# Reordering the work around a 16-state scan: GpSimd's diagonals, the output accumulation, the keys' mean squares, the skip term and the FFN scales

**Trace summary.** The page is one execution under the profiler, slowest core; times in us unless marked ns, Lnnn a source line. Parts: engine busy times, 40 slices in busy tenths (PEclk is TensorE's granted clock), DMA queues, the critical chain, the costliest instruction groups (busy, mean ns, idle before and its releaser), DMA issues.

```text
span 108.3 us, 1970 instructions; the slowest of 8 cores (105.2 to 108.3 us)
## 1 busy us (share of the span) xinstructions
PE 94.5 (87%) x728; PEld 78.8 (73%) x728; DVE 63.7 (59%) x133; ACT 60.3 (56%) x146; POOL 48.1 (44%) x65
## 2 busy tenths in 40 slices
PE   5999998894999796993999879938899999999990
PEld 4877586764997685892999869926798866676870
DVE  1019588993776799978587320595184268824301
ACT  1337899994499999508756343402976133515310
POOL 8101998089987999899996000340000010000000
PEclk9999999999999999999589999999999999999999
DMA  2979914799999999610000000000000000000001
GB/s 27 306 161 316 318 42 70 244 297 282 326 308 323 307 295 364 257 70 5 0 0 0 0 6 0 0 0 0 6 6 0 0 0 0 0 0 0 0 0 48
DMA packets 3080, 11.87 MB, mean 110 GB/s; under 512 B 488, under 2 KB 1016, under 8 KB 2688
## 3 DMA queue, kind: packets, MB, share of 16 engines
q1 hardware_dynamic: 2768, 11.41, 35.0%
q10 hardware_dynamic: 304, 0.35, 1.0%
HBM read 11.62 MB, written 0.14 MB: 109 GB/s over the span
## 4 chain that ended last, share of the span: by engine, by line
PE 57%; POOL 15%; issue 8%; DMA 7%; DVE 7%; ACT 4%; POOLq 0%; DVEq 0%
PE ps L1163 11%; PE ps L1022 7%; PE ps L1153 6%; POOL pb L364 5%; DMA csb<-c_rows 5%; PE ps L898 5%; PE ps L1103 3%; POOL diag L399 3%; PE ps L1009 2%; PE ps L1035 2%; DVE cv L686 2%; PE ps L1091 2%; PE ps L1110 2%; PE ps L1060 2%; POOL zh L416 1%
## 5 line engine op out<-in xcount | busy, mean ns | idle before, releaser
L738 DVE TENSOR_TENSOR_SCAN hb<-dA,ps 128x512 f32<-128x512 f32 x15 | 17.7, 1208 | 4.8 <-POOL pb L364 2.6
L989 PEld LDWEIGHTS ps<-diag,duT 128*128 128x128 f32 x96 | 12.1, 192 | 2.0 <-issue 0.7
L364 POOL TENSOR_TENSOR pb<-hb,csb 128x256 f32<-128x256 f32 x15 | 10.7, 730 | 4.9 <-DMA csb<-c_rows 3.4
L572 ACT ACTIVATE dA<-dt_sb,negA 128x255 f32<-128x255 f32 x30 | 12.8, 499 | 0.1
L989 PE MATMUL ps<-diag,duT 128*128 128x128 f32 x96 | 12.4, 276 | 0.5 <-ACT duT L576 0.5
L1009 PE MATMUL ps<-pb,cst 128*128 128x256 f32 x32 | 9.8, 398 | 3.2 <-POOL pb L364 3.2
L1163 PE MATMUL ps<-w13s,bT 128*128 128x352 f32 x40 | 12.6, 461 | 0.0
L1163 PEld LDWEIGHTS ps<-w13s,bT 128*128 128x128 f32 x40 | 7.4, 190 | 3.4
L560 ACT ACTIVATE raw_gu<-ps,r_half 128x176 f32<-128x176 f32 x10 | 4.1, 407 | 8.3 <-PE ps L1163 8.3
L328 POOL TENSOR_SCALAR mags<-mags 128x512 f32<-128x512 f32 x4 | 5.9, 1487 | 5.6 <-ACT mags L605 5.6
L1022 PE MATMUL ps<-xn,raw_gu 128*128 128x128 f32 x48 | 7.2, 325 | 1.4 <-issue 1.4
(11 more groups left out here) (230 smaller groups left out, 208.1 us busy)
## 6 DMA issues: line engine op xcount, KB each, us to landing
w13s<-in_w SPq DMA_DIRECT2D x2, 1760.0 KB, 20.4
w2s<-in_w SPq DMA_DIRECT2D x1, 1792.0 KB, 28.3
raw_gu<-in_w_gu SPq DMA_DIRECT2D x3, 512.0 KB, 10.9
raw_dn<-in_w_dn SPq DMA_DIRECT2D x1, 768.0 KB, 12.5
csb<-c_rows SPq DMA_DIRECT2D x1, 704.0 KB, 8.2
wo<-in_w_o SPq DMA_DIRECT2D x1, 512.0 KB, 12.2
con<-in_cons SPq DMA_DIRECT2D x1, 406.0 KB, 9.6
csb<-c_rows SPq DMA_DIRECT2D x1, 320.0 KB, 5.9
```

Source lines behind the costliest of these rows:

```text
L364: g.tensor_tensor(pb[:, n % 3], hb[:, n % 3, :, L - OWN:], c, ALU.mult).then_inc(sem["p"], 1)
L572: a.activation(dA[:, n % 3, e, 1:L], dt_sb[:, e, 1:L], ACT.Exp, scale=negA[:, e, n:n + 1]).then_inc(sem["dA"], 1)
L738: v.tensor_tensor_scan(flat(hb[:, n % 3]), flat(dA[:, n % 3]), ps[:, input_bank(n), :], 0.0, ALU.mult, ALU.add).then_inc(sem["h"], 1)
L989: mm = pe.matmul(to, duT[:, t, e * P:e * P + P], diag[:, t, DIAG.index(n), :], start=True, stop=True)
```

**Timings so far.**

| | before |
|---|---|
| time, median of 3 runs | 111.12 us (110.69 to 111.88) |
| the profiled execution | 110.2 us, span of its slowest core 108.3 us |
| spans, cores 0 to 7 | 106.6, 106.8, 107.0, 108.3, 106.0, 105.7, 105.2, 106.1 us |
| mean granted TensorE clock, cores 0 to 7 | 1.0, 0.984, 1.0, 0.984, 1.0, 0.984, 1.0, 1.0 |
| busy share PE, DVE, ACT, POOL | 87%, 59%, 56%, 44% |

**Reference program.**

```python
# x: (4, 256, 256), ctx_1024: (4, 256, 128)
x = x + tanh(g_xattn[0]) * mamba(ctx_1024, z=layernorm(x))
x = x + tanh(g_ffn[0]) * quantized_ffn(layernorm(x))
x = x + tanh(g_xattn[1]) * attention(layernorm(x), ctx_1024)   # q/k layer-normalised per head
x = x + tanh(g_ffn[1]) * mixture_of_experts(layernorm(x))      # 8 experts, top 2, and 2 shared
def mamba(h, z):            # d_inner 256, d_state 16, 256 time steps
    u = silu(conv1d(h @ in_proj.T) + conv_b)
    dt_low, Bm, Cm = split(x_proj @ u)
    dt = softplus(dt_low @ dt_proj + dt_b)
    def step(state, (d, b, c, u)):
        state = state * exp(d * A) + (d * u) * b     # per state n of 16
        return state, state @ c
    return (ys + D * u) * silu(z)
def quantized_ffn(x):       # weights rounded to float8_e4m3 first
    gate = silu((x @ q(gate_w)) * gate_scale)
    up = (x @ q(up_w)) * up_scale
    return (gate * up) @ q(down_w) * down_scale
```

**Patch.** Four things are moved, and nothing that is computed changes. (1) GpSimd makes the diagonals of states 5 to 8 in front of its first product, and those of states 10 to 13 one half at a time; z's reciprocal deviation and the shifts go in front of the first product, and two of the three rounding steps of piece 6 behind the last one. (2) TensorE accumulates four states behind its inputs, not three. (3) ScalarE's square of the centred keys, their mean square on TensorE, its logarithm and exponential, and the skip term D*u (ud) go later, the last three behind the last decay; the skip term is added just before the last accumulation, and VectorE makes khat behind xn. The first FFN product goes to bank 2 and the second to bank 6, which khat frees. (4) halfgs and gsu are made on GpSimd before the scan. Pieces 2 and 6 change places in ScalarE's order of magnitudes.

```diff
 C_FIRST = 5
-YLAG = 3
+YLAG = 4
...
-            return (0, 6, 2, 1, 3, 7, 8, 4, 5).index(piece) + 1
+            return (0, 2, 6, 1, 3, 7, 8, 4, 5).index(piece) + 1
...
         VB = 0, 4
-        GU = 6, 2, 1, 3, 7, 5
+        GU = 2, 6, 1, 3, 7, 5
         DN = 0, 4
...
                 g.tensor_scalar(halfD[:, :], vec[:, V_D:V_D + 2], 0.5, None, ALU.mult).then_inc(sem["small"], 1)
+                g.tensor_scalar(halfgs[:, :], vec[:, V_GS:V_GS + MF], 0.5, None, ALU.mult).then_inc(sem["small"], 1)
+                g.wait_ge(sem["small"], 2)
+                g.tensor_tensor(gsu[:, :], halfgs[:, :], vec[:, V_US:V_US + MF], ALU.mult).then_inc(sem["small"], 1)
                 rounding_step(0, 0)
...
                 diagonals(0)
+                diagonals(1)
                 for n in range(NS - 1):
...
                 yield T["y"]
+                rounding_step(6, 1)
+                rounding_step(6, 2)
                 rounded(7)
...
+            def diagonal_half(i, t):
+                n, d0 = DIAG_G[i], DIAG.index(DIAG_G[i][0])
+                one = ident.rearrange("p (a c) -> p a c", a=1).to_broadcast([P, 4, P])
+                b = bt[:, t, n[0]:n[3] + 1].rearrange("p (n a) -> p n a", a=1).to_broadcast([P, 4, P])
+                g.tensor_tensor(diag[:, t, d0:d0 + 4, :], one, b, ALU.mult).then_inc(sem["diag"], 1)
+
...
                 loaded(g, "small")
-                n, d0 = DIAG_G[i], DIAG.index(DIAG_G[i][0])
                 for t in range(T2):
-                    one = ident.rearrange("p (a c) -> p a c", a=1).to_broadcast([P, 4, P])
-                    b = bt[:, t, n[0]:n[3] + 1].rearrange("p (n a) -> p n a", a=1).to_broadcast([P, 4, P])
-                    g.tensor_tensor(diag[:, t, d0:d0 + 4, :], one, b, ALU.mult).then_inc(sem["diag"], 1)
+                    diagonal_half(i, t)
             def later_diagonals():
-                for i, n in ((1, 0.5), (2, 4.5)):
-                    yield T["scan"] + T["d"] * n + 1
-                    diagonals(i)
+                for t in range(T2):
+                    yield T["scan"] + T["d"] * (2.2 + t) + 1
+                    diagonal_half(2, t)
             def gate_of_z():
-                yield T["scan"] + T["d"] * 1.5
+                yield T["scan"] + 0.9
                 g.wait_ge(sem["pool_const"], 1)
...
                 g.tensor_tensor(zn[:, :], zr[:, :], zmv[:, :, 0], ALU.mult).then_inc(sem["zshift"], 1)
-                yield T["scan"] + T["d"] * 8
+                yield T["scan"] + T["d"] * 6.2 + 1
                 for e in range(2):
                     g.tensor_scalar(zh[:, e, :], xzs[:, e, L - OWN:], zmv[:, e, 0:1], zr[:, e:e + 1], ALU.subtract, ALU.mult).then_inc(sem["zhat"], 1)
-                yield T["scan"] + T["d"] * 11
+                yield T["scan"] + T["d"] * 9.2 + 1
                 g.wait_ge(sem["zhat"], 2)
...
             def pieces():
-                for step in range(3):
-                    yield T["scan"] + T["d"] * (7.4 + 1.5 * step) + 1
-                    rounding_step(6, step)
+                yield T["scan"] + T["d"] * 12.2 + 1
+                rounding_step(6, 0)
...
-                yield T["y"] + 1
+                yield T["y"] + 2
                 squared_now(X1C, sq, "sq1", "x1c")
...
                 magnitude(5)
-                a.wait_ge(sem["scaled"], 1)
+                a.wait_ge(sem["small"], 2)
                 for m in range(MF):
...
                 yield at(6.3)
-                magnitude(6)
-                yield at(7.5)
...
                 magnitude(2)
-                yield at(15.3)
+                yield at(10.3)
+                magnitude(6)
+                yield at(NS + 0.6)
+
+                a.wait_ge(sem["kln"], 1)
                 magnitude(1)
...
                 magnitude(3)
+                yield at(NS + 0.9)
                 magnitude(7)
...
             def constants():
-                yield T["scan"] + T["d"] * 8
-                scale(halfgs[:, :], vec[:, V_GS:V_GS + MF], 0.5)
+                yield T["scan"] + T["d"] * NS - 0.9
                 a.wait_ge(sem["small"], 1)
...
                 a.activation(bqr[:, :], ps[:, KC, 0:D], ACT.Copy, scale=1.0 / P).then_inc(sem["bqr"], 1)
-                yield T["scan"] + T["d"] * 6.8
+                yield T["scan"] + T["d"] * 12.8
                 a.wait_ge(sem["kc"], 1)
                 a.activation(flat(ksq[:, :, :]), ps[:, KB, :], ACT.Square).then_inc(sem["ksq"], 1)
-                yield T["scan"] + T["d"] * 11.1
+                yield T["scan"] + T["d"] * (NS + 0.3) - 0.9
                 a.wait_ge(sem["kvar"], 1)
                 a.activation(flat(kr[:, :, :]), ps[:, KC, :], ACT.Ln, bias=con[:, K_QK:K_QK + 1]).then_inc(sem["kln"], 1)
-                yield T["scan"] + T["d"] * 12.1
+                yield T["scan"] + T["d"] * (NS + 0.8) - 0.9
                 a.wait_ge(sem["kln"], 1)
...
                 v.tensor_tensor(pb[:, n % 3], hb[:, n % 3, :, L - OWN:], c, ALU.mult).then_inc(sem["p_last"], 1)
-                v.wait_ge(sem["krstd"], 1)
-                v.tensor_tensor(flat(khat[:, :, :]), ps[:, KB, :], flat(kr[:, :, :]), ALU.mult).then_inc(sem["khat"], 1)
                 v.wait_ge(sem["zg"], 1)
...
                 rounded(3)
-                v.wait_ge(sem["small"], 2)
+                v.wait_ge(sem["small"], 3)
                 v.wait_ge(sem["r1"], 1)
...
                 v.tensor_tensor(xn[:, :, :], ps[:, X1C[0]:X1C[1] + 1:2, 0:P], rr[:, :].rearrange("p (a c) -> p a c", a=1).to_broadcast([P, K2, P]), ALU.mult).then_inc(sem["xn"], 1)
+                v.wait_ge(sem["krstd"], 1)
+                v.tensor_tensor(flat(khat[:, :, :]), ps[:, KB, :], flat(kr[:, :, :]), ALU.mult).then_inc(sem["khat"], 1)
                 rounded(4)
...
                     hidden(m)
-                v.wait_ge(sem["scaled"], 2)
+                v.wait_ge(sem["scaled"], 1)
                 v.wait_ge(sem["x1"], 1)
...
                 copied(X2C, x2s, "x2s", "x2c", "sq2")
-                v.wait_ge(sem["scaled"], 3)
+                v.wait_ge(sem["scaled"], 2)
                 for j in range(K2):
...
                 v.tensor_scalar(r_half[:, :], r3[:, :], 0.5, None, ALU.mult).then_inc(sem["r_half"], 1)
-                v.wait_ge(sem["scaled"], 5)
+                v.wait_ge(sem["scaled"], 4)
                 v.scalar_tensor_tensor(r_gate[:, :], r3[:, :], r3[:, :], halftg[:, :], ALU.mult, ALU.mult).then_inc(sem["r_gate"], 1)
...
-            def constants():
-                yield T["scan"] + T["d"] * 12 + 0.1
-                v.wait_ge(sem["scaled"], 1)
-                v.tensor_tensor(gsu[:, :], halfgs[:, :], vec[:, V_US:V_US + MF], ALU.mult).then_inc(sem["small"], 1)
-
...
-            together(main(), pieces(), gate_of_z(), constants(), keys())
+            together(main(), pieces(), gate_of_z(), keys())
...
                             pe.matmul(ps[:, VB[1], 0:D], kin[:, 2, :], wkvd[:, D:], start=True, stop=True).then_inc(sem["v_ps"], 1)
-                        if k == 9:
+                        if k == NS - 1:
                             pe.wait_ge(sem["ud"], 2)
...
-
-                pe.wait_ge(sem["khat"], 1)
                 pe.wait_ge(sem["xn"], 1)
                 for m in range(MF):
+                    if GU[m] == KB:
+                        pe.wait_ge(sem["khat"], 1)
                     gate_up(m)
...
                 mm.then_inc(sem["bq_ps"], 1)
-                yield T["scan"] + T["d"] * 9
+                yield T["scan"] + T["d"] * 14.5
                 pe.wait_ge(sem["ksq"], 1)
```

**Estimate beforehand.** From 20.94 to 45.61 us VectorE's scans were taken to pace the kernel, its larger waits being for GpSimd. 3.2 - 0.8 - 0.4 = 2.0 us off took 111.1 to 109.1 us, range 107.7 to 110.8.

**Effect.** Change in run time: -4.2%.

| | before | after |
|---|---|---|
| time, median of 4 runs | 110.91 us (110.52 to 111.88) | 106.60 us (106.0 to 107.89) |
| the profiled execution, span of its slowest core | 110.2, 108.3 us | 106.0, 104.2 us |
| spans, cores 0 to 7 | 106.6, 106.8, 107.0, 108.3, 106.0, 105.7, 105.2, 106.1 | 102.2, 101.7, 102.3, 104.2, 101.7, 104.2, 102.4, 101.9 |
| stretch of scans, cores 0 to 7 (us) | 25.1, 22.4, 25.9, 24.7, 25.2, 22.4, 23.8, 24.7 | 19.5, 19.5, 19.5, 19.5, 19.5, 19.5, 19.5, 19.5 |
| busy share PE, DVE, ACT, POOL | 87%, 59%, 56%, 44% | 89%, 60%, 58%, 47% |

The ratio is 0.958, 95% interval 0.949 to 0.967: 4.2% faster. Medians are over all executions, while every ratio leaves out those in which one die ran over 1% longer at a lower clock, or that took over 1.5% more than the fastest of the same kernel.

A forecast was written before the change was run, and what follows sets the result against it.

The forecast's parts named there:

- 3.2 us from GpSimd: In the stage of scans: product waits nearly gone and gsu off VectorE, together up to 3.2 us saved.
- 0.4 us behind the last scan: On TensorE after the last scan: the skip term's pair of matmuls, 0.60 us in the row, costs about 0.4 us.
- the waits for products go, 2.6 us: At VectorE's scans: with diagonals, z's small operations and rounding moved on GpSimd, 2.6 us of product waits nearly go.
- 0.8 us given back to waits for decays and inputs: In the stage: once GpSimd is fast, VectorE, ScalarE and TensorE wait for one another, costing 0.8 us.
- gsu, 0.60 us between two scans, leaves VectorE: On VectorE between two scans: gsu's 0.60 us goes away, part of the up to 3.2 us.
- The half clock stays: At the FFN's start: the half-clock stretch was thought to stay, with no gain or loss in the sum.

**Why the gain was twice the one predicted.**

**The main cause.** The scans' waits went away altogether, not in part. Before, the fifteen scans of core 3 with VectorE's side work took 24.7 us, 4.8 us of it waiting. After, they took 19.5 us, 0.3 us of it waiting. The main cause, as the part that costs most when it is undone alone, is the swap of two small operations on ScalarE: without it the scans take 0.5 to 3.2 us longer, by when a load lands. Before, ScalarE came early in the stage to the magnitude of weight piece 6, 0.63 us of work, and stood until the load of the down weights had landed, with the next decays queued behind it. ScalarE's timeline of the kernel before, core 3:

```profile
27.46 0.89 ACT L613 ACTIVATE sp<-duT,bt 128x256 f32<-128x256 f32 x2
29.78 0.63 ACT L605 ACTIVATE mags<-raw_dn 128x512 f32<-128x512 f32 x1 [1.43 <-DMA raw_dn<-in_w_dn]
...
30.89 0.89 ACT L572 ACTIVATE dA<-dt_sb,negA 128x255 f32<-128x255 f32 x2
```

And after:

```profile
26.41 0.58 ACT L613 ACTIVATE ps<-raw_gu 128x512 f32<-128x512 f32 x1
...
31.01 0.61 ACT L613 ACTIVATE mags<-raw_dn 128x512 f32<-128x512 f32 x1
```

At 26.41 us now stands piece 2, whose weights have long been there, and piece 6 comes at 31.01 us, behind its load. With this swap alone undone in the changed kernel, the time was that of the kernel before (1.003 of it, against 0.958 with the swap), and the scans took up to 22.7 us. With it undone but the load issued one place earlier, the gain was largely back (0.969, scans 19.8 to 20.4 us). With piece 6 alone moved in the kernel before, no scan waited for decays any more, and the scans took 22.2 us in the median of the cores against 24.7.

The waits of the kernel before must be read with care here. The profile puts them down as 2.6 us for GpSimd's products, 1.3 for ScalarE's decays and 0.8 for TensorE's inputs. Core 3, scans 7, 8 and 9, with the products and decays around them:

```profile
30.64 1.41 POOL L364 TENSOR_TENSOR pb<-hb,csb 128x256 f32<-128x256 f32 x2
...
31.87 1.22 DVE L738 TENSOR_TENSOR_SCAN hb<-dA,ps 128x512 f32<-128x512 f32 x1 [0.67 <-ACT dA L572]
...
32.99 0.89 ACT L572 ACTIVATE dA<-dt_sb,negA 128x255 f32<-128x255 f32 x2
33.17 0.73 POOL L364 TENSOR_TENSOR pb<-hb,csb 128x256 f32<-128x256 f32 x1 [1.12 <-DVE hb L738]
...
33.97 1.22 DVE L738 TENSOR_TENSOR_SCAN hb<-dA,ps 128x512 f32<-128x512 f32 x1 [0.88 <-POOL pb L364]
...
35.86 1.22 DVE L738 TENSOR_TENSOR_SCAN hb<-dA,ps 128x512 f32<-128x512 f32 x1 [0.67 <-ACT dA L572]
```

The scan at 33.97 us is scan 8. The program makes it wait for product 5, the first of the two at 30.64 us and done by 31.4, and not for product 7, at 33.17 us, which happens to end just ahead of it (33.90 us). What it got late are the decays of state 8, done at 33.88 us. So products held the scans only once, 1.7 us at scan 4; decays held them three times, 2.2 us, all behind the magnitude that waited for its load.

That one instruction's wait holds all behind it shows in the first of these timelines: the decays of state 7, ready to be made from 27.87 us on (the end of scan 4), run at 30.89 us, behind a magnitude that waited 1.43 us. The Trainium skill says in "PSUM — Partial Sum Buffer" (Engine vs sequencer instructions) that the queues of ScalarE, VectorE and GpSimd are strict FIFO, and this trace agrees.

**Step by step.** The prediction was: 3.2 us from GpSimd, less 0.8 us that other engines take back, less 0.4 us behind the last scan, so 2.0 us off. Measured from the start of the FFN's first product on core 3 (51.44 to 47.34 us) it is 4.1 us.

- *Right in the step, too large in size: the waits for products go, 2.6 us.* They went, but only 1.7 us of them were waits for products; 0.9 us were the decays of state 8 (above). With the diagonals of states 5 to 8 alone put back behind the first product, the stretch of scans (from the start of the first to the end of the last) grew from 19.5 to 20.5 us. GpSimd's whole part alone (diagonals, z's small operations and rounding at their new places), on the kernel before, gave 0.992 of the time.
- *Wrong, and the step that failed: 0.8 us given back to waits for decays and inputs.* The prediction took the waits for decays as a sign of ScalarE's load, which would come out as soon as GpSimd was fast. They came of idle time: in the stage ScalarE stood 1.43 us for the load and 1.7 us for z's small operations on GpSimd. It was the load that counted: with piece 6 alone moved, the wait for z's operations stayed (1.4 us on core 1), and no scan waited for decays. The prediction didn't price ScalarE's swap at all. What it feared did happen where the swap was missing: with GpSimd's part alone the scans waited 1.5 to 2.8 us for decays on the six cores where the load came late (read as above), and not at all on the two where it was in time. In the full change the waits for decays (2.2 us) and for inputs (0.8 us) fell to nothing, so the term is a gain of 3.0 us and not a loss of 0.8.
- *Left out: the accumulation one state later.* The prediction gave it no term. With three states again in the changed kernel, two scans waited 1.2 us for inputs in all, the stretch was 20.7 or 20.8 us on every core and the kernel took 0.975 of the time before.
- *Right: gsu, 0.60 us between two scans, leaves VectorE.* But its work is 0.14 us; on core 3 the other 0.46 us were waiting for GpSimd (last section). With piece 6 alone moved, gsu stayed on VectorE and took 0.14 us.
- *Mis-sized: 0.4 us behind the last scan; it is 1.4.* From the end of the last scan to yo, VectorE's first use of the finished sum, it was 1.75 us before (45.61 to 47.36) and is 3.12 us after (40.20 to 43.32). The skip term is 0.43 us of it, as predicted. The rest, 0.94 us, is that the scans now outrun TensorE: its value products (the attention's, placed ahead of the last two accumulations) began 0.72 us before the last scan's end and now begin 0.22 us after it (40.42 us).

TensorE and GpSimd of the changed kernel in front of those value products, core 3:

```profile
37.65 1.49 POOL L328 TENSOR_SCALAR mags<-mags 128x512 f32<-128x512 f32 x1
...
39.10 1.41 POOL L368 TENSOR_TENSOR pb<-hb,csb 128x256 f32<-128x256 f32 x2
...
39.88 0.70 PE L1014 MATMUL ps<-pb,cst 128*128 128x256 f32 x2 [0.40 <-POOL pb L368]
...
40.42 1.03 PE L1004 MATMUL ps<-wkv,kin 128*128 128x256 f32 x4
```

GpSimd's one rounding step left in the stage, 1.49 us, delays the last products, TensorE waits 0.40 us for one, and the value products follow. That the delay is due to this step is read from these rows and was not tried by itself. Two kernels speak for it. Both leave the skip term where it was and move this rounding step to its new place: with piece 6 alone moved, yo comes 2.2 us behind the last scan, and with GpSimd's part alone 2.4 to 2.6 us, against 1.75 us before.

**The account.** Stretch of scans 5.2 us less, its start 0.2 us sooner (20.94 to 20.73), 1.4 us given back behind it: 4.0 us to yo (47.36 to 43.32), and the rest of the kernel is unchanged. The single parts, undone one at a time, cost the stretch 1.3 us (accumulation), 1.0 us (diagonals) and 0.5 to 3.2 us (piece 6, by when the load lands). The parts don't add up one by one: whatever GpSimd gains ahead of a late load is waited away at that load. Taken alone on the kernel before, GpSimd's part gives 0.992 and piece 6's move 0.984 of the time, together 2.4% by their sum where the whole change gives 4.2%. But on the two cores where the load came in time GpSimd's part alone brought the scans to 21.3 us, and of the 1.9 us from there to 19.5, 1.4 were waits for inputs, which the later accumulation takes away. How much moving the keys' mean squares gave was not tried.

**The half clock stays**, as predicted. On core 3 the granted clock is 0.50 from 48 to 50 us now (1.2 of 2.4 GHz), before it from 53 to 55 us. The two cores that had such a stretch in the profiled execution span 104.2 us, the six others 101.7 to 102.4 us. From first to last weight load, the FFN's gate and up products take 6.9 us on core 3 in both kernels (51.4 to 58.3, 47.3 to 54.2), and 5.2 us on core 0 at full clock (51.5 to 56.7, 47.0 to 52.2): 1.7 us on the slowest core before and after, and no part of the gain. In the two microseconds before those products TensorE was busy for 0.7 us on core 3 and on core 0 alike (45 to 47 us, after the change); why the clock fell on the one and not on the other stays open.

**What to carry to other kernels.**

When engines work in step, look on each one for the instruction that waits for a load, however small its work, and count what queues behind it: a wait of 1.4 to 2.8 us in front of a 0.6 us side task held up four engines. Don't take a consumer's wait for an engine as a sign that this engine is full; ask first whether the engine itself stood idle, and for what. Nor take the name beside a wait on trust where an instruction waits for several: look up which result it needs, and when that was done. And before you subtract "what other engines will take back", check each operation that the diff reorders, also those that look like housekeeping: a swap of two entries in a list was, undone alone, the dearest term here.

**What the hardware showed beside that.**

A tiny VectorE operation can be held by GpSimd. gsu multiplies 128x6 by 128x6, all in SBUF. In the kernel before it takes 0.14 us on core 6, where it starts ahead of GpSimd's rounding step, and 1.03 us on core 1, where it starts inside one. Core 1:

```profile
37.94 1.27 POOL L334 TENSOR_TENSOR raw_dn<-raw_dn,mags 128x512 f32<-128x512 f32 x1
...
38.20 1.03 DVE L884 TENSOR_TENSOR gsu<-halfgs,st_in 128x6 f32<-128x6 f32 x1
```

Core 6:

```profile
39.45 0.14 DVE L884 TENSOR_TENSOR gsu<-halfgs,st_in 128x6 f32<-128x6 f32 x1
39.51 1.28 POOL L334 TENSOR_TENSOR raw_dn<-raw_dn,mags 128x512 f32<-128x512 f32 x1
```

On core 1 it ends at 39.23 us and GpSimd's operation at 39.21 us; on core 3 (0.60 us) at 42.25 and 42.24 us. The Trainium skill names such a contention in "GPSIMD Engine Reference" (1. Specifications): the SBUF interfaces are shared with VectorE, for VectorE instructions with two SBUF inputs among others. The traces agree, and show its size here: until GpSimd's instruction ends, and it can be more than one instruction. On core 2 gsu takes 2.37 us:

```profile
40.08 1.29 POOL L334 TENSOR_TENSOR raw_dn<-raw_dn,mags 128x512 f32<-128x512 f32 x1
...
40.40 2.37 DVE L884 TENSOR_TENSOR gsu<-halfgs,st_in 128x6 f32<-128x6 f32 x1
...
41.31 1.43 POOL L364 TENSOR_TENSOR pb<-hb,csb 128x256 f32<-128x256 f32 x2
```

It ends at 42.77 us, with the second of two products (42.74 us) that followed the rounding step without a gap. The next scan stands behind it, and this core has the longest stretch before, 25.9 us.
